# A four-layer network with experts: the first layer's weights loaded on their own, group statistics in three groups, and two kinds of PSUM copies moved to ScalarE

### Which function is being tuned?

```python
x = x + conv1x1(softmax(q k / sqrt(C)) v)       # q, k, v of group_norm(x), one head, 256 x 256 scores per sample
x = x + squeeze_expand(_gn(x))                  # 1x1 to 16 channels, ReLU, then 1x1 and 3x3 to 64 each, ReLU
t = _to_tokens(x)                               # (4, 256, 128): each sample transposed
t = t + sliding_window_attention(_ln_t(t))      # 8 heads of 16, window 64
t = t + ffn_with_binarized_weight(_ln_t(t))
t = t + causal_attention(_ln_t(t))              # 8 heads of 16
t = t + mixture_of_experts(_ln_t(t))            # 8 experts, hidden size 512, top 2
x = _from_tokens(t, x)

def _gn(v, G=32, eps=1e-05):
    B_, C_, H_, W_ = v.shape
    g = v.reshape(B_, G, C_ // G, H_, W_)
    m = jnp.mean(g, axis=(2, 3, 4), keepdims=True)
    s = jnp.var(g, axis=(2, 3, 4), keepdims=True)
    return ((g - m) / jnp.sqrt(s + eps)).reshape(v.shape)
```

### Which lines change?

The first layer's columns of `pk` (`wq`, `wk`, `wv`, `ident`, `wp`: 640 columns, 320 KB) are now a transfer by themselves, behind samples 0 and 1. Sample 2 comes behind it on the same queue, and the rest (1520 KB) is issued when the 320 KB have landed. Group statistics are taken for sample 0, for sample 1, and for samples 2 and 3. The copies of the tokens out of PSUM go from VectorE to ScalarE, and so do those of the values of samples 0 and 1 in the first windowed attention. VectorE takes the token statistics of each sample by itself. `keep_clock` has 8+3+3+3 matmuls up to the first projection instead of 8+5+1, and 1 in the second part instead of 6+1. The lists of all engines are reordered, most in the first three parts, some pairs of neighbours later.

```diff
-EARLY = AT["aq"]
+EARLY = AT["squeeze"]
+GROUPS = (((0,), (1,), (2, 3)), ((0,), (1,), (2, 3)))
...
-            for n in range(B - 1):
+            for n in range(B - 2):
                 sp.dma_start(xs[n][:, :], x[n]).then_inc(x_in[n], 16)
             sp.dma_start(pk[:, FIRST:EARLY], packed[:, FIRST:EARLY]).then_inc(consts_in, 16)
+            sp.dma_start(xs[B - 2][:, :], x[B - 2]).then_inc(x_in[B - 2], 16)
+            sp.wait_ge(consts_in, 16)
             sp.dma_start(pk[:, EARLY:PACKED], packed[:, EARLY:PACKED]).then_inc(consts2_in, 16)
...
             power(0, 2)
-            power(0, 3)
             masked_keys(0, 0)
             masked_keys(0, 1)
+            power(0, 3)
             after_norm(0, 3)
...
+            def tokens(n):
+                act.wait_ge(tok_full, n + 1)
+                copy(t[n][:, :, :], tiles(two[n][1][:, 0:T])).then_inc(tok_ready, 1)
+            def copy_values(a, n):
+                act.wait_ge(atv_full[n % 2], passed(a, n) + 1)
+                halves = vh[n][:, :, :].rearrange("k t (g x) -> k (t g) x", g=2)[:, :, 0:HG * HP]
+                copy(halves.rearrange("k s (r p) -> k s r p", p=HP)[:, :, :, 0:HD],
+                     lane[n][1][:, 0:T].rearrange("k (s r d) -> k s r d", r=HG, d=HD)).then_inc(av_ready[n % 2], 1)
...
             group_stats(0, 0)
-            keep_clock(rest_a, 5)
+            keep_clock(rest_a, 3)
             group_stats(0, 1)
-            keep_clock(rest_a, 1)
+            keep_clock(rest_a, 3)
             pe.wait_ge(consts_in, 16)
             fold()
+            keep_clock(rest_a, 3)
             first_project(0)
             first_values(0)
+            group_stats(0, 2)
...
-            group_stats(1, 0)
-            keep_clock(rest_a, 6)
-            squeeze(0)
             squeeze(1)
-            group_stats(1, 1)
-            keep_clock(rest_a, 1)
-            convolve(0)
+            group_stats(1, 2)
+            turn_tokens(0)
+            keep_clock(rest_b, 1)
             convolve(1)
...
-            tokens([0, 1])
-            norm_variance([0, 1])
+            norm_variance([1])
+            norm(0, 1)
...
-            copy_values(0, 0)
...
-            copy_values(0, 1)
```

More of the change, by code:

```diff
@@ L49, with group_of @@
 FIRST = AT["wq"]
-EARLY = AT["aq"]
+EARLY = AT["squeeze"]
+GROUPS = (((0,), (1,), (2, 3)), ((0,), (1,), (2, 3)))
+def group_of(j, p):
+    return j * len(GROUPS[0]) + p
 GAMMA, BETA, BQ, BK, BV, BP, BSQ, BCONV = range(8)
@@ L202, in build @@
                 "pT0_full", "pT0_ready", "av0_full", "fold_full", "fold_ready", "x1_ready"))
-        sq_full, spad_ready, spad2_ready, conv_full, conv_ready, x2_ready, tok_full = (
-            sem(n) for n in ("sq_full", "spad_ready", "spad2_ready", "conv_full", "conv_ready", "x2_ready", "tok_full"))
+        sq_full, spad_ready, spad2_ready, conv_full, conv_ready, x2_ready, tok_full, tok_ready = (
+            sem(n) for n in ("sq_full", "spad_ready", "spad2_ready", "conv_full", "conv_ready", "x2_ready", "tok_full", "tok_ready"))
         ln_ve, ln_rstd, ln_h, lnT_full, lnT_ready = (
@@ L413, in _ @@
             for j in range(2):
-                for p, ns in enumerate(PAIRS):
-                    pool.wait_ge(ve_ready, 2 * j + p + 1)
+                for p, ns in enumerate(GROUPS[j]):
+                    pool.wait_ge(ve_ready, group_of(j, p) + 1)
                     of = slice(ns[0], ns[-1] + 1)
@@ L661, in _ @@
             first_exps(0)
+            first_exps(1)
             first_queries(2)
+            first_probs_turned(0)
             first_keys(2)
@@ L673, in _ @@
             squeezed(0)
+            convolved(0)
             squeezed(1)
-            convolved(0)
+            tokens(0)
             convolved(1)
             squeezed(2)
+            tokens(1)
             squeezed(3)
+            turned(0, 0)
             convolved(2)
             convolved(3)
-            turned(0, 0)
             turned(0, 1)
+            upper_queries(0, 0)
+            tokens(2)
             upper_keys(0, 0)
-            upper_queries(0, 0)
+            tokens(3)
             upper_keys(0, 1)
             upper_queries(0, 1)
+            copy_values(0, 0)
             masked_keys(0, 1, 0)
             masked_keys(0, 1, 1)
+            copy_values(0, 1)
+            exps(0, 0, 0)
             exps(0, 1, 0)
-            exps(0, 0, 0)
+            exps(0, 0, 1)
+            exps(0, 0, 2)
             exps(0, 1, 1)
-            exps(0, 0, 1)
+            exps(0, 1, 2)
             turned(0, 2)
-            exps(0, 0, 2)
             turned(0, 3)
-            exps(0, 1, 2)
             probs_turned(0, 0, 1)
@@ L798, in _ @@
             exps(1, 2, 3)
+            exp_of_gap(0)
+            exps(1, 2, 4)
             exps(1, 3, 4)
-            exps(1, 2, 4)
+            probs_turned(1, 2, 3)
             probs_turned(1, 3, 3)
-            probs_turned(1, 2, 3)
+            exps(1, 2, 5)
             exps(1, 3, 5)
-            exps(1, 2, 5)
-            exp_of_gap(0)
+            probs_turned(1, 2, 5)
             probs_turned(1, 3, 5)
-            probs_turned(1, 2, 5)
             turn_routes(0)
+            inverse_sums_turned(1, 2)
             inverse_sums_turned(1, 3)
-            inverse_sums_turned(1, 2)
             def hidden(blk):
@@ L844, in group_stats @@
             def group_stats(j, p):
-                pe.wait_ge(cs_ready, 2 * j + p + 1)
-                ns = PAIRS[p]
-                mm(two[ns[0]][1][:, 0:4], const("group"), cmv[:, ns[0]:ns[-1] + 1, :],
+                pe.wait_ge(cs_ready, group_of(j, p) + 1)
+                if (j, p) == (1, 0):
+                    pe.wait_ge(w_mean_read, 1)
+                ns = GROUPS[j][p]
+                mm(two[ns[0]][j][:, 0:2 * len(ns)], const("group"), cmv[:, ns[0]:ns[-1] + 1, :],
                    start=True, stop=True).then_inc(gs_ready, 1)
@@ L1103, in squeeze @@
             def squeeze(n):
+                if n == 0:
+                    pe.wait_ge(consts2_in, 16)
                 pe.wait_ge(hn_ready, B + n + 1)
@@ L1160, in _ @@
             squeeze(3)
-            turn_tokens(0)
             turn_tokens(1)
+            turn(0, 0)
             convolve(2)
@@ L1165, in _ @@
             turn_tokens(2)
-            turn(0, 0)
+            turn(0, 1)
             turn_tokens(3)
-            turn(0, 1)
+            project_queries(0, 0)
             project_keys(0, 0)
-            project_queries(0, 0)
             project_keys(0, 1)
@@ L1174, in _ @@
             values(0, 1)
+            scores(0, 0, 0)
+            scores(0, 0, 1)
             scores(0, 1, 0)
-            scores(0, 0, 0)
             scores(0, 1, 1)
-            scores(0, 0, 1)
+            turn_probs(0, 0, 0)
+            scores(0, 0, 2)
             turn_probs(0, 1, 0)
             scores(0, 1, 2)
-            turn_probs(0, 0, 0)
-            scores(0, 0, 2)
+            scores(0, 0, 3)
+            mix(0, PAIRS[0], 0)
+            scores(0, 0, 4)
+            turn(0, 2)
+            turn(0, 3)
             scores(0, 1, 3)
[L1184 to L1187, removed]
             turn_probs(0, 0, 1)
             turn_probs(0, 1, 1)
-            scores(0, 0, 4)
             scores(0, 1, 4)
             turn_probs(0, 0, 2)
+            mix(0, PAIRS[0], 1)
             turn_probs(0, 1, 2)
-            mix(0, PAIRS[0], 1)
+            turn_probs(0, 0, 3)
             scores(0, 0, 5)
-            turn_probs(0, 0, 3)
             project_queries(0, 2)
             mix(0, PAIRS[0], 2)
+            turn_probs(0, 1, 3)
             scores(0, 1, 5)
-            turn_probs(0, 1, 3)
             turn_probs(0, 0, 4)
@@ L1221, in _ @@
             turn_probs(0, 3, 0)
+            scores(0, 2, 2)
+            turn_probs(0, 2, 0)
             scores(0, 3, 2)
-            turn_probs(0, 2, 0)
-            scores(0, 2, 2)
             turn(1, 1)
@@ L1336, in _ @@
             hidden(0, range(0, 1))
+            turn_probs(1, 2, 4)
             turn_probs(1, 3, 4)
             mix(1, PAIRS[1], 3)
-            turn_probs(1, 2, 4)
+            turn_probs(1, 2, 5)
+            hidden(0, range(1, 2))
             turn_probs(1, 3, 5)
-            hidden(0, range(1, 2))
+            turn_routes(0)
+            turn_inverse_sums(1, 2)
             hidden(0, range(2, 3))
-            turn_probs(1, 2, 5)
-            turn_routes(0)
+            turn_inverse_sums(1, 3)
             mix(1, PAIRS[1], 4)
             mix(1, PAIRS[1], 5)
-            turn_inverse_sums(1, 3)
-            turn_inverse_sums(1, 2)
             hidden(0, range(3, 4))
@@ L1409, in group_variance @@
             def group_variance(j, p, eps):
-                ns = PAIRS[p]
+                ns = GROUPS[j][p]
                 of = slice(ns[0], ns[-1] + 1)
-                dve.wait_ge(gs_ready, 2 * j + p + 1)
-                step(V.tensor_copy(gmv[:, of, :], two[ns[0]][1][:, 0:4].rearrange("c (n s) -> c n s", n=2)))
+                dve.wait_ge(gs_ready, group_of(j, p) + 1)
```

(98 more changed lines are left out.)

44 lines of the change are left out of this document (23 added, 21 removed).

### What did one profiled run look like?

How to read it: one execution, slowest core, us unless ns; L and a number is a source line. 1 busy time by engine, 2 the same in 40 slices (tenths; PEclk the granted TensorE clock), 3 DMA queues, 4 the chain that set the end, 5 groups by cost and what they waited for, 6 DMA issues and landing times.

```text
span 236.8 us, 4624 instructions
## 1 busy us (share of the span) xinstructions
PE 225.3 (95%) x1495; PEld 172.5 (73%) x1495; DVE 204.7 (86%) x524; ACT 168.1 (71%) x498; POOL 92.1 (39%) x155
## 2 busy tenths in 40 slices
PE   7899898999999999999999998999999999999995
PEld 2697566677776687676876675887888888888885
DVE  4678889985989989999798965999999996799986
ACT  2276355899769997799969968666557766666660
POOL 6200325668885856277825819924200000000000
PEclk9999999999999999999999999999999999999999
DMA  6910000000310300030000303510110002612001
GB/s 177 373 45 4 0 0 0 1 3 14 121 47 4 89 0 3 0 93 0 3 1 0 91 1 116 155 44 28 55 53 0 3 0 79 190 44 79 13 1 44
DMA packets 9463, 11.71 MB, mean 49 GB/s; under 512 B 720, under 2 KB 6096, under 8 KB 9312
## 3 DMA queue, kind: packets, MB, share of 16 engines
q1 hardware_dynamic: 9008, 11.16, 15.3%
q10 hardware_dynamic: 432, 0.27, 0.4%
HBM read 10.87 MB, written 0.56 MB: 48 GB/s over the span
## 4 chain that ended last, share of the span: by engine, by line
PE 61%; DVE 14%; ACT 9%; POOL 9%; DMA 3%; issue 3%; SPq 1%; POOLq 0%; ACTq 0%; DVEq 0%
PE bank L1031 6%; PE bank L1046 6%; PE bank L1043 6%; PE bank L1044 6%; PE bank L1033 6%; PE bank L1032 6%; ACT early_prob L588 4%; PE bank L955 4%; DVE negmax L1475 4%; POOL w_lo L434 3%; DMA pk<-packed 3%; PE bank L980 2%; PE bank L889 2%; PE bank L931 2%; POOL w_hi L432 2%
## 5 line engine op out<-in xcount | busy, mean ns | idle before, releaser
L821 ACT ACTIVATE hb<-bank,pk 128x512 f32<-128x512 f32 x64 | 43.0, 710 | 19.6 <-PE bank L1033 19.6
L1853 DVE TENSOR_TENSOR hlo<-hb,hhi 128x512 fp32r<-128x512 f32 x64 | 46.1, 741 | 4.8 <-ACT hhi L824 3.7
L588 ACT ACTIVATE prob<-bank,negmax 128x192 f32<-128x192 f32 (+1 forms) x64 | 28.8, 480 | 5.5 <-DVE negmax L1475 5.2
L1475 DVE TENSOR_REDUCE negmax<-bank 128x2 f32<-128x384 f32 (+2 forms) x48 | 29.8, 640 | 2.7 <-PE bank L937 2.3
L544 ACT ACTIVATE probT<-bank 128x512 f32<-128x512 f32 x38 | 23.0, 639 | 5.9 <-PE bank L955 4.3
L1031 PE MATMUL bank<-xhi,w_hi 128*128 128x512 f32 x64 | 25.6, 399 | 1.2 <-ACT hhi L824 1.1
L434 POOL TENSOR_TENSOR w_lo<-w_raw,w_hi 128x256 fp32r<-128x256 f32 x32 | 25.2, 788 | 2.6
L1043 PE MATMUL bank<-hhi,w_hi 128*128 128x512 f32 (+2 forms) x68 | 25.9, 381 | 0.0
L1046 PE MATMUL bank<-hlo,w_hi 128*128 128x512 f32 (+2 forms) x68 | 25.9, 381 | 0.0
L1044 PE MATMUL bank<-hhi,w_lo 128*128 128x512 f32 (+2 forms) x68 | 25.8, 380 | 0.0
L1033 PE MATMUL bank<-xhi,w_lo 128*128 128x512 f32 x64 | 25.0, 390 | 0.0
(11 more groups left out here) (159 smaller groups left out, 525.2 us busy)
## 6 DMA issues: line engine op xcount, KB each, us to landing
w_raw<-w SPq DMA_DIRECT2D x16, 256.0 KB, 3.1
comb_b<-routes SPq DMA_DIRECT2D x16, 256.0 KB, 3.2
pk<-packed SPq DMA_DIRECT2D x1, 1280.0 KB, 8.9
pk<-packed SPq DMA_DIRECT2D x1, 560.0 KB, 6.3
xs<-x SPq DMA_DIRECT2D x3, 128.0 KB, 2.6
out<-acc SPq DMA_DIRECT2D x3, 128.0 KB, 1.7
xs<-x ACTq DMA_DIRECT2D x1, 128.0 KB, 3.0
pk<-packed ACTq DMA_DIRECT2D x1, 68.0 KB, 2.5
```

The costliest lines, as they stand in the source:

```text
L588: last = nc.scalar.activation(prob_of(n, u)[:, of], lane[n][u % 2][:, of], ACT.Exp, bias=negmax[n][:, unit_query(u), h:h + 1], accum_out=s ...
L821: nc.scalar.activation(hb[blk % 2][:, j, :], h_bank[j][:, :], ACT.Relu, bias=bias).then_inc(h_ready, 1)
L1475: V.tensor_reduce(negmax[n][:, unit_query(u), heads[0]:heads[-1] + 1], lane[n][u % 2][:, :].rearrange("q (h k) -> q h k", h=len(heads))[:, ...
L1853: V.tensor_tensor(hlo[blk % 2][:, j, :], hb[blk % 2][:, j, :], hhi[blk % 2][:, j, :].bitcast(F32), ALU.subtract).then_inc(hlo_ready, 1)
```

### How long did it take before?

| what | before |
|---|---|
| median time | 238.69 us |
| profiled execution's own time | 238.59 us |
| its span | 236.8 us |
| TensorE busy | 225.3 us (95%) |
| VectorE busy | 204.7 us (86%) |
| ScalarE busy | 168.1 us (71%) |
| GpSimd busy | 92.1 us (39%) |
| columns `wq` to `conv` of the constants | 560 KB, 6.3 us from issue to landing |
| the rest of the constants | 1280 KB, 8.9 us from issue to landing |
| granted clock of TensorE | 1.00 in every stretch |

### What was predicted before the run?

The prediction took as bounds the early constants' load, a VectorE, TensorE and ScalarE relay to about 49 us, then TensorE to 70 us. Gains 2.2 + 0.7 + 0.8 = 3.7 us, less 0.4 us, gave 235.4 us, range 233.6 to 237.6 us.

### What happened to the run time?

The kernel needs nearly the same time, 0.38% less.

| | before | after |
|---|---|---|
| median time | 238.44 us (238.24 to 238.84, 6 runs) | 237.66 us (237.14 to 237.86, 6 runs) |
| ratio to before | 1 | 0.9962, 95% interval 0.9951 to 0.9973 |
| span of the profiled execution | 236.8 us | 235.7 us |
| TensorE busy | 225.3 us | 225.4 us |
| VectorE busy | 204.7 us | 203.4 us |

What follows compares the result with a forecast made beforehand.

Steps and rivals of the forecast that it cites:

- The load bounds the start, and 2.2 us come off: At the start: the early constants' load holds the chain until 8.37 us; landing at about 5.7 us, it saves 2.2 us.
- ScalarE has room, so copies taken off VectorE are worth 0.7 us: In the relay, 37 to 49 us: token and values copies leave busy VectorE for ScalarE, which has room; 0.7 us gained.
- Fewer fillers let other work in, 0.8 us: TensorE, 24 to 31 us: six fewer fillers free about 1.6 us for other work, half counted, 0.8 us gained.
- Time won early reaches the end: Up to 70 us: each stretch waits for the one before, so time won early should mostly reach the end.
- GpSimd starts late behind one more maximum, 0.4 us off: GpSimd's weight work, behind the first attention's last norm: one more VectorE maximum stands ahead, so 0.4 us is taken off.
- The slower outcome: First attention: late norm 3 keeps GpSimd's chain no earlier, reordered pairs cost some 0.6 us; 239.3 us, slower chance 0.07.

### Why was the prediction wrong?

The main cause of the measured 0.8 us is a reordering for which the prediction's sum had no term. At the end of the second attention the gates, the turned inverse sums and the mixing change places. Put alone on the kernel before, this took the ratio to 0.9928, which is 1.7 us (1.5 us by the medians). Two things make it up: TensorE no longer stands 1.06 us for ScalarE between attention and experts, and GpSimd ends its weight work 3.9 us earlier, so that a pair of VectorE's subtractions takes 1.29 instead of 1.91 us. The parts need each other: the gates moved ahead without the rest gained nothing (ratio 1.001), the rest without the gates gained 0.6 us in its trace (ratio 0.9973, 0.9934 to 1.0012). All the rest of the change, for which it is named, costs 0.65 us (ratio 1.0027, 1.0003 to 1.005, without that reordering).

Step by step:

- The load bounds the start, and 2.2 us come off. Wrong. The constants did land 3.1 us earlier, at 5.3 us where about 5.7 us were forecast, but the normalized input, which needs no such constants, was itself only ready at about the same time as they were. The first projection, which had waited for both, came 0.98 us earlier. With the order of transfers changed alone there was no gain (ratio 1.0039, 0.9999 to 1.0079): the normalized input was not written before 8.59 us. The forecast had sample 0's input ready near 6.5 us, and it was written from 7.45 to 7.85 us, as VectorE's list puts sample 1's variance and sample 2's statistics ahead of it and fillers on TensorE held that variance back by up to 0.68 us.
- ScalarE has room, so copies taken off VectorE are worth 0.7 us. Wrong. The copies were made late on ScalarE, behind queries that were not there yet, and VectorE stood idle for 2.02 us just where it had done this work before. From the first projection of the windowed attention to the start of GpSimd's weight work it took 13.16 us where the old opening takes 11.85 to 11.88 us. With copies and statistics put back into that idle time this was 12.59 us, and the kernel took 237.23 us, an interval that overlaps that of the changed kernel.
- Fewer fillers let other work in, 0.8 us. The work came in and the time did not. From 24 to 31 us seven fillers (1.75 us) left, and TensorE's other work rose from 4.47 to 5.68 us. But before the change TensorE had stood idle for 0.55 us right behind six of them, waiting for VectorE: a filler in a wait costs nothing, and so its removal brings nothing.
- Time won early reaches the end. It held only for time lost: without the reordering at the end the trace was 0.71 us late at 130 us and 0.72 us late at the last matmul. Time won early has to pass two chains at 66 to 70 us. With the norms ahead of three maxima, GpSimd ended its keys 2.2 us earlier and then waited 1.75 us; the time stayed that of the changed kernel.
- GpSimd starts late behind one more maximum, 0.4 us off. Right in kind and direction: it started 0.83 us later than before in the trace. The size is uncertain, as four traces with the old opening put that start at 49.02 to 49.95 us and this one at 50.06 us.
- The slower outcome was named at 239.3 us, with norm 3 late, GpSimd no earlier, and 0.6 us of new waits in the reordered pairs behind it. Without the reordering at the end 239.61 us was measured, beside 238.89 us before. The late norm and the late GpSimd are in the trace. The new waits are not: from GpSimd's start to 130 us the traces take 80.6 to 80.7 us with either opening. That the number came so near is in this part luck.

The sum had no term for the calls reordered behind 130 us. This term was put at nothing and measured 1.7 us. The idle 1.06 us of TensorE and the 1.91 us of two subtractions stood in the trace of before.

What stays open: how the opening's loss divides. The statistics account for 0.6 of the 1.3 us lost between 37 and 50 us by one trace, and the times do not set this apart. VectorE's order ahead of sample 0's input, and TensorE's list, in which the convolutions of samples 2 and 3 stand ahead of the projections of sample 0, were read from the traces and not tried.

### What carries over to other kernels?

Before a wait is priced, look for the second input that arrives just behind it: the gain is the distance between the two, not the length of the wait. Work in an engine's idle time is free where it stands; moved to an idler engine it is only as early as its place in that engine's list. Read every hunk of a reordering against the trace, the small ones at a seam between two stages above all, and time the parts both alone and together, as two that gain 1.8 us together may give nothing and 0.6 us apart.

### What did the runs show of the hardware?

GpSimd beside VectorE stretches both. Two 128x512 float32 subtractions with both inputs in SBUF took 1.91 us beside GpSimd's splitting and 1.29 us without; a cast of the same size took 0.61 to 0.95 us beside it and 0.42 us without. GpSimd's own subtraction of 128x256 went from 0.73 to 1.07 us.

One program's transfers land at different times. The profiled runs of two kernels with the same transfers and the same opening, the kernel before and the one with only the reordering at the end of the second attention, began the statistics of sample 2 at 4.88 and at 6.10 us. In the second VectorE waited 1.21 us for that sample, and TensorE was 0.72 us later in it at 130 us:

```profile
6.10 0.75 DVE L1395 BATCH_NORM_STATS2 stats<-xs 128x6 f32<-128x256 f32 x2 [1.21 <-DMA xs<-x]
```

Two more kernels with this opening began at 4.82 and 5.07 us. A difference of 0.7 us in the opening of two single traces is therefore no finding; the medians are needed, and differences are best taken from one stretch to the next within a trace.
